# Summing bias-weighted weight rows with ScalarE and accumulating DMAs at the start of an attention block

**Profile.** The page is one execution under the profiler, slowest core; times in us unless marked ns, Lnnn a source line. Parts: engine busy times, 40 slices in busy tenths (PEclk is TensorE's granted clock), DMA queues, the critical chain, the costliest instruction groups (busy, mean ns, idle before and its releaser), DMA issues.

```text
span 2150.9 us, 23339 instructions
## 1 busy us (share of the span) xinstructions
PE 2127.5 (99%) x9400; PEld 1761.4 (82%) x9400; DVE 1387.8 (65%) x1966; ACT 793.9 (37%) x1165; POOL 304.5 (14%) x117
## 2 busy tenths in 40 slices
PE   6999999999999999999999999999999999999999
PEld 5888888888888888888888888888888888888887
DVE  8574675747658476674756757477573765847555
ACT  3351524415244261433514335152441614326141
POOL 4111110101102011120111101111020111201110
PEclk8999999999999999999999999999999999999999
DMA  3101020010200102001010100102001020010101
GB/s 120 40 11 69 1 79 1 20 59 1 79 1 30 50 1 79 1 35 44 10 69 0 61 19 15 64 1 79 1 20 59 1 79 1 30 50 1 40 0 40
DMA packets 30491, 72.94 MB, mean 34 GB/s; under 512 B 3504, under 2 KB 3760, under 8 KB 30384
## 3 DMA queue, kind: packets, MB, share of 16 engines
q1 hardware_dynamic: 30384, 71.46, 9.1%
HBM read 37.89 MB, written 33.55 MB: 33 GB/s over the span
## 4 chain that ended last, share of the span: by engine, by line
PE 98%; DVE 1%; issue 0%; DMA 0%; SPq 0%; ACT 0%; DVEq 0%
PE ring L167 33%; PE ring L168 32%; PE ring L169 32%; DVE p_lo L465 0%; DVE stats L487 0%; DMA xs<-wq 0%; DVE xs L551 0%; DVE run_max L474 0%; PE small L201 0%; DVE g_lo L480 0%; PE small L197 0%; DVE h_lo L520 0%; SPq L136 0%; ACT p_hi L305 0%; DVE h_bias L515 0%
## 5 line engine op out<-in xcount | busy, mean ns | idle before, releaser
L167 PE MATMUL ring<-h_hi,tv_hi 128*128 128x512 f32 x1024 | 399.8, 390 | 0.0
L169 PE MATMUL ring<-h_hi,tv_lo 128*128 128x512 f32 x1024 | 398.6, 389 | 0.0
L168 PE MATMUL ring<-h_lo,tv_hi 128*128 128x512 f32 x1024 | 398.5, 389 | 0.0
L167 PE MATMUL ring<-p_hi,tv_hi 128*128 128x512 f32 x1024 | 398.3, 389 | 0.0
L168 PE MATMUL ring<-p_lo,tv_hi 128*128 128x512 f32 x1024 | 398.3, 389 | 0.0
L169 PE MATMUL ring<-p_hi,tv_lo 128*128 128x512 f32 x1024 | 398.3, 389 | 0.0
L365 ACT ACTIVATE tv_hi<-ring,t_bias 128x512 fp32r<-128x512 f32 x128 | 88.3, 690 | 667.5 <-PE ring L169 667.5
L344 ACT ACTIVATE stage<-ring,keybias 128x512 f32<-128x512 f32 x256 | 173.4, 684 | 282.8 <-PE ring L169 282.8
L349 ACT ACTIVATE stage<-stage 128x512 f32<-128x512 f32 x256 | 161.5, 631 | 200.8 <-DVE stage L613 200.8
L592 DVE SCALAR_TENSOR_TENSOR tv_lo<-ring,t_bias,tv_hi 128x512 fp32r<-128x512 f32 x128 | 95.8, 750 | 202.8 <-ACT tv_hi L365 202.8
L608 DVE TENSOR_TENSOR run_max<-run_max,stage 128x512 f32<-128x512 f32 x192 | 132.4, 690 | 144.9 <-ACT stage L344 143.2
(11 more groups left out here) (96 smaller groups left out, 2964.5 us busy)
## 6 DMA issues: line engine op xcount, KB each, us to landing
xs<-x_in SPq DMA_DIRECT2D x64, 512.0 KB, 5.8
out<-xs SPq DMA_DIRECT2D x128, 256.0 KB, 2.0
xs<-wk SPq DMA_DIRECT2D x4, 256.0 KB, 3.9
xs<-wq SPq DMA_DIRECT2D x4, 256.0 KB, 4.8
stage<-wv SPq DMA_DIRECT2D x4, 256.0 KB, 8.2
stage<-wo_t SPq DMA_DIRECT2D x4, 256.0 KB, 8.5
avg<-block_avg SPq DMA_DIRECT2D x1, 64.0 KB, 8.1
eye<-ident SPq DMA_DIRECT2D x1, 64.0 KB, 8.7
```

What stands on the lines that cost most here:

```text
L167: nc.tensor.matmul(ps_out, st_hi, m_hi, start=first, stop=False)
L168: nc.tensor.matmul(ps_out, st_hi, m_lo, start=False, stop=False)
L169: return nc.tensor.matmul(ps_out, st_lo, m_hi, start=False, stop=last)
```

**Starting point.**

| what | value |
|---|---|
| median of the runs | 2152.97 us |
| profiled execution, its own time | 2152.89 us |
| its span | 2150.9 us |
| TensorE matmul (PE) | 2127.5 us, 99% |
| VectorE (DVE) | 1387.8 us, 65% |
| ScalarE (ACT) | 793.9 us, 37% |
| GpSimd (POOL) | 304.5 us, 14% |
| granted TensorE clock, mean | 0.997 |

**Computes.**

```python
# x: (16, 512, 32, 32) float32; 32 groups of 16 channels
h = group_norm(x, gn_w, gn_b)                    # mean and variance over 16 channels x 1024 pixels
qkv = einsum('oc,bcn->bon', qkv_w, h) + qkv_b    # 1536 x 512 weights, bias per output channel
q, k, v = split(qkv, 3, axis=1)
attn = softmax(einsum('bcn,bcm->bnm', q, k) / sqrt(512), axis=-1)
o = einsum('bnm,bcm->bcn', attn, v)
out = x + einsum('oc,bcn->bon', out_w, o) + out_b
```

**Patch.** The three vectors are no longer built by VectorE and GpSimd in buffers of their own. ScalarE multiplies the raw weight rows in place by their bias; DMAs issued by GpSimd with an accumulate operation then add the rows of step 0 to those of step 2, of step 1 to step 3, and of 2 to 3, so that the sum stands where the last rows were. The group mean's matmul moves into the last step of the first product, the variance's between the two products, and the matmuls of the first two vectors into the last step of the second product. Of the four tiles of image 0's full h, VectorE writes two and ScalarE two; the last of these waits until TensorE has read the vectors. The order of VectorE's instructions changes with it.

```diff
--- before.py
+++ after.py
@@ -77,8 +77,8 @@
 
         raw = [xs[:, 1, :, :].rearrange("p k n -> p (k n)").rearrange("p (k n) -> p k n", k=MT), stage]
         w_hi, w_lo = ([t[:, w, :, :] for w in range(2)] for t in (p_hi, p_lo))
-        weighted = [run_max, all_max, run_sum]
-        chunk = all_sum
+
+        weighted = [raw[0][:, 2 * CT - 2, :], raw[0][:, 2 * CT - 1, :], raw[1][:, 2 * CT - 1, :]]
 
 
         later_full = stage[:, :, :].rearrange("p m n -> p (m n)").rearrange("p (k n) -> p k n", k=CT)
@@ -97,8 +97,10 @@
         s_ones, s_half, s_warm = sem("ones_set"), sem("minus_half_set"), sem("elementwise_ready")
         s_whi = [sem(f"weights{w}_hi_done") for w in range(2)]
         s_wlo = [sem(f"weights{w}_lo_done") for w in range(2)]
-        s_weighted = [sem(f"rows_weighted{v}") for v in range(3)]
-        s_chunk = [None] + [sem(f"chunk_weighted{v}") for v in (1, 2)]
+        s_rows = [sem(f"rows_weighted{w}") for w in range(2)]
+        s_even, s_odd, s_rows_sum = ([sem(f"{n}{w}") for w in range(2)]
+                                     for n in ("even_rows_added", "odd_rows_added", "rows_summed"))
+        s_first = [sem(f"first_h_full{k}") for k in range(CT)]
         s_prod = [sem(f"product{w}_done") for w in range(2)]
         s_prod_hi = [sem(f"product{w}_hi_done") for w in range(2)]
         s_prod_lo = [sem(f"product{w}_lo_done") for w in range(2)]
@@ -186,7 +188,7 @@
                     pe.wait_ge(s_result, b * 8 + j - A0 + 1)
 
             def weight_vector(v, dst):
-                pe.wait_ge(s_weighted[v], CT)
+                pe.wait_ge(s_rows_sum[v // 2], DMA)
                 for i in range(CT):
                     a = nc.tensor.matmul(dst[:, i:i + 1], weighted[v][:, i * P:(i + 1) * P], ones[:, :],
                                          start=True, stop=True)
@@ -200,7 +202,7 @@
                 pe.wait_ge(s_norm, n * NORM + 4)
                 nc.tensor.matmul(ps_var, avg[:, :], spread[:, :], start=True, stop=True).then_inc(s_var, 1)
 
-            def product_step(w, k, dst):
+            def product_step(w, k, dst, between=None):
 
                 pe.wait_ge(s_wlo[w], k + 1)
                 for i in range(CT):
@@ -208,25 +210,30 @@
                     if w == 1 and k == 0 and i == CT - 1:
 
                         pe.wait_ge(s_prod_lo[0], 1)
+                    if i == 2 and between:
+                        between()
                     a = three(dst(i), w_hi[w][:, 2 * k, cs], w_lo[w][:, 2 * k, cs], w_hi[w][:, 2 * k + 1, :],
                               w_lo[w][:, 2 * k + 1, :], k == 0, k == CT - 1)
                     if k == CT - 1:
                         a.then_inc(s_prod[w], 1)
 
-
-            for k in range(CT):
-                product_step(0, k, lambda i: ring[:, i, :])
-            pe.wait_ge(s_avg, DMA)
-            group_mean(0)
-            product_step(1, 0, lambda i: bank(i - CT))
+            def first_mean():
+                pe.wait_ge(s_avg, DMA)
+                group_mean(0)
+
+            def first_vectors():
+
+                pe.wait_ge(s_norm, 5)
+                pe.wait_ge(s_ones, 1)
+                weight_vector(0, ps_kd)
+                weight_vector(1, ps_tb)
+
+
+            for k in range(CT):
+                product_step(0, k, lambda i: ring[:, i, :], first_mean if k == CT - 1 else None)
             group_var(0)
-            for k in range(1, CT):
-                product_step(1, k, lambda i: bank(i - CT))
-
-            pe.wait_ge(s_norm, 5)
-            pe.wait_ge(s_ones, 1)
-            weight_vector(0, ps_kd)
-            weight_vector(1, ps_tb)
+            for k in range(CT):
+                product_step(1, k, lambda i: bank(i - CT), first_vectors if k == CT - 1 else None)
 
             def t_units(b):
                 for j in range(NB * CT):
@@ -317,8 +324,26 @@
                 nc.scalar.activation(h_full(n)[:, k, :], xs[:, n % 2, k, :], ACT.Identity, bias=h_bias[:, k:k + 1],
                                      scale=h_scale[:, k:k + 1]).then_inc(s_hf, 1)
 
+            def weighted_rows(w, sides, k):
+                act.wait_ge(s_wlo[w], k + 1)
+                for side, bias in sides:
+                    rows = raw[w][:, 2 * k + side, :]
+                    nc.scalar.activation(rows, rows, ACT.Identity,
+                                         scale=col[:, bias + k:bias + k + 1]).then_inc(s_rows[w], 1)
+
+            def first_full(k):
+
+                act.wait_ge(s_rows_sum[0], DMA)
+                if k == CT - 1:
+                    act.wait_ge(s_vec, 2)
+                nc.scalar.activation(h_full(0)[:, k, :], xs[:, 0, k, :], ACT.Identity, bias=h_bias[:, k:k + 1],
+                                     scale=h_scale[:, k:k + 1]).then_inc(s_first[k], 1)
+
             for k in range(CT):
                 weight_part(0, k)
+            act.wait_ge(s_col, DMA)
+            for k in (0, 2, 1, 3):
+                weighted_rows(0, ((0, BQ), (1, BK)), k)
             for k in range(CT):
                 weight_part(1, k)
             for i in range(CT):
@@ -326,6 +351,10 @@
             act.wait_ge(s_norm, NORM)
             for k in range(CT):
                 h_part(0, k)
+            first_full(2)
+            first_full(3)
+            for k in (0, 2, 1, 3):
+                weighted_rows(1, ((1, BV),), k)
             for i in range(CT):
                 product_part(1, i, u_hi, bank(i - CT))
             act.wait_ge(s_vec_sb, 2)
@@ -340,7 +369,7 @@
                     act.wait_ge(s_kb, b + 1)
                     if b == 0:
 
-                        act.wait_ge(s_weighted[2], CT)
+                        act.wait_ge(s_vec, 3)
                 nc.scalar.activation(stage[:, m, :], bank(u), ACT.Identity,
                                      bias=keybias[:, m:m + 1]).then_inc(s_copied, 1)
 
@@ -396,17 +425,22 @@
             pool.wait_ge(s_half, 1)
 
             nc.gpsimd.tensor_tensor(rstd[:, :], minus_half[:, :], minus_half[:, :], ALU.add).then_inc(s_warm, 1)
-            def weighted_rows(v, w, side, bias, k):
-                pool.wait_ge(s_w[w][k], 2 * DMA)
-                rows, by = raw[w][:, 2 * k + side, :], col[:, bias + k:bias + k + 1].to_broadcast([P, C])
-                if k == 0:
-                    nc.gpsimd.tensor_tensor(weighted[v][:, :], rows, by, ALU.mult).then_inc(s_weighted[v], 1)
-                else:
-                    pool.wait_ge(s_weighted[v], k)
-                    nc.gpsimd.tensor_tensor(chunk[:, :], rows, by, ALU.mult).then_inc(s_chunk[v], 1)
-                    pool.wait_ge(s_chunk[v], k)
-                    nc.gpsimd.tensor_tensor(weighted[v][:, :], weighted[v][:, :], chunk[:, :],
-                                            ALU.add).then_inc(s_weighted[v], 1)
+            def rows(w, k):
+
+                return raw[w][:, 2 * k + w:2 * k + 2, :]
+
+            def add_rows(w):
+
+                sides = 2 - w
+                pool.wait_ge(s_rows[w], 2 * sides)
+                nc.gpsimd.dma_start(rows(w, 2), rows(w, 0), accum_op=ALU.add).then_inc(s_even[w], DMA)
+                pool.wait_ge(s_rows[w], 4 * sides)
+                nc.gpsimd.dma_start(rows(w, 3), rows(w, 1), accum_op=ALU.add).then_inc(s_odd[w], DMA)
+
+            def sum_rows(w):
+                pool.wait_ge(s_even[w], DMA)
+                pool.wait_ge(s_odd[w], DMA)
+                nc.gpsimd.dma_start(rows(w, 3), rows(w, 2), accum_op=ALU.add).then_inc(s_rows_sum[w], DMA)
 
             def inverse_deviation(n):
                 if n == 0:
@@ -414,12 +448,11 @@
                 pool.wait_ge(s_norm, n * NORM + 5)
                 nc.gpsimd.tensor_tensor(rstd[:, :], veps[:, :], minus_half[:, :], ALU.pow).then_inc(s_rstd, 1)
 
-            pool.wait_ge(s_col, DMA)
-            for k in range(CT):
-                weighted_rows(1, 0, 1, BK, k)
+            add_rows(0)
             inverse_deviation(0)
-            for k in range(CT):
-                weighted_rows(2, 1, 1, BV, k)
+            sum_rows(0)
+            add_rows(1)
+            sum_rows(1)
 
             def key_dot_all(b):
                 lone_wait(pool, s_dot, (b + 1) * CT)
@@ -465,16 +498,6 @@
                 nc.vector.tensor_tensor(w_lo[w][:, here, :], raw[w][:, here, :], w_hi[w][:, here, :].bitcast(FP32),
                                         ALU.subtract).then_inc(s_wlo[w], 1)
 
-            def weighted_rows(k):
-                rows, by = raw[0][:, 2 * k, :], col[:, BQ + k:BQ + k + 1]
-                if k == 0:
-                    a = nc.vector.tensor_scalar(weighted[0][:, :], rows, by, None, ALU.mult)
-                else:
-                    dve.wait_ge(s_weighted[0], k)
-                    a = nc.vector.scalar_tensor_tensor(weighted[0][:, :], rows, by, weighted[0][:, :], ALU.mult,
-                                                       ALU.add)
-                a.then_inc(s_weighted[0], 1)
-
             def product_rest(w, i, dst_lo, dst_hi, src):
                 dve.wait_ge(s_prod_hi[w], i + 1)
```

(30 more changed lines are left out.)

**After the run.** About level: a run takes 0.27% less time than it did.

The changed kernel takes 2147.61 us (median of ten runs, 2146.73 to 2148.36) against 2153.82 us (2151.29 to 2156.78) for the kernel before, measured beside it: a ratio of 0.9973, 95% interval 0.9964 to 0.9983. It is faster by 6.2 us in the medians and by 4.3 us in the spans of the two profiled executions (2150.9 and 2146.6 us): the profiled execution of the changed kernel was the slowest of its ten (2148.36 us), and that of the kernel before (2152.89 us) lies 0.9 us under the median.

The account below looks back on a forecast made before the run. TensorE was taken to bound the kernel nearly everywhere (99% busy), VectorE its start. T units at about 40 instead of 47.2 us (7 us) and no low clock (2 us) sum to 9 us: 2144 us, between 2138 and 2149.

Parts of the forecast that it names:

- the earlier T units: Start of image 0: the first T unit begins at about 40 instead of 47.2 us, a gain of 7 us.
- the low clock that went: Behind TensorE's 8.7 us gap at the start: 12 matmuls in 4 us instead of 20; without this, 2 us are won.
- the contention only ahead of the statistics: Beside GpSimd's multiplies, VectorE's four weight remainders took 6.8 us, against 4.7 us for the same four later.
- the four passes' 5.5 us: VectorE's work on image 0's full h: 5.5 us, written in the prediction beside two of the four passes, together.
- The statistics end at 17 us: VectorE's start: without three row additions (3.8 us), a multiply (0.5 us) and GpSimd's multiplies, statistics end about 5 us earlier.
- The DMAs delay the value weights by 2 to 3 us: Start-up loads: 512 KB accumulating DMAs delay value weights 2 to 3 us; last weight remainders near 34, second product ends near 39.
- Two of the four full-h passes move to ScalarE: Image 0's full h: two passes, 5.5 us together, leave VectorE for ScalarE, which was idle for 9.4 us there.
- The sum: Start of image 0: 7 us from the first T unit's earlier start plus 2 us without low clock, 9 us.
- The way to a slower kernel: Start: an accumulating DMA takes over 15 us, full h and the vectors come late, 2160 us; chance of slower 0.05.

**Why the kernel became faster, and by less than the start gained.**

The forecast was 2144 us, a gain of 9 us, within 2138 to 2149; measured were 2147.61 us and a gain of 6.2 us in the medians (4.3 us in the traces). The direction and the place were right: the start changed, and behind the first few score matmuls both kernels run the same. The two terms of the sum came out near their forecast, 6.2 us for 7 by the earlier T units and 1.8 us for 2 by the low clock that went, though the first by another path than forecast. A third term was missing, 3.6 us given back where the scores begin.

**The main cause of the gain is that GpSimd no longer weights and adds rows beside VectorE's work on h; ending the part of that contention which lay behind the statistics was, alone, worth as much as the whole change.** In the kernel before, VectorE's chain set the start of the T units (47.2 us). GpSimd weighted rows beside it until 41 us, and a pass over full h took 1.5 to 1.6 instead of 0.8 us, a remainder of h 2.3 instead of 1.2. With six of GpSimd's operations for the third vector left out of the kernel before, and nothing else, it took 2146.8 us against 2152.45 (0.9969, interval 0.9956 to 0.9981) and the T units began at 42.8 us; the whole change measured 0.9973 and 41.0 us. The forecast saw the contention only ahead of the statistics (it put 6.8 against 4.7 us for the weight remainders) and not in the work on h, where 4.4 us of the start lay. It also gave the four passes' 5.5 us as if two of them took it.

**"The statistics end at 17 us"** was right: they ended at 16.7 us instead of 22.1, and the variance was read at 20.9 us instead of 28.6. Taking the variance early, alone, in the kernel before gave 0.9994 (0.9985 to 1.0003), not told from no change: GpSimd's additions then began earlier and slowed VectorE there, and the T units began 1.7 us earlier in the trace.

**"The DMAs delay the value weights by 2 to 3 us"** was too small, and its way into the T units was not seen. The last weight pair was rounded at 25.5 us instead of 20.8, 4.7 us later. The forecast looked at when its remainder would be ready (34 us, which held), but in ScalarE's program the hi parts of the first product stood behind that pair. VectorE waited for them until 27.1 us and TensorE until 27.8 us, and 12 matmuls then ran at the lower clock. From there TensorE was busy without a gap into the T units at 41.0 us. The forecast had VectorE as the bound, the second product ending near 39 us and the T units starting at about 40. VectorE was through with the first product's remainders at 37.4 us, and the second product, which ended at 41.0 us after that wait and the low clock, set the start. That the start came within about 1 us of the forecast is in part luck. Without the adding DMAs of the query and key rows the kernel took 2141.8 us (0.9943 of before, 0.9928 to 0.9957); with them, and only the hi parts put ahead of the last pair, 2143.0 us (0.9949, 0.9934 to 0.9963).

**"Two of the four full-h passes move to ScalarE"** was booked as a relief and was a cost. With both put back on VectorE the changed kernel took 2144.9 us instead of 2147.6 (0.9964 and 0.9973 of before, intervals overlapping; the span is 3.5 us shorter), with the T units at 41.3 us, nearly as in the changed kernel, because the last pass held ScalarE for 4.6 us in front of work that others needed.

**The sum ended at the first T unit, and that was the step that failed.** It took all behind it as fixed. An earlier start of T brings the scores nearer to the chain of the key bias: dot on VectorE, all-reduce on GpSimd (6.2 us), key bias, and behind it in VectorE's program the remainders of T. That chain had come late by itself: the third vector's DMAs stood in front of GpSimd's two all-reduces, and in front of the first of these, a small one, lay a further 6.1 us without an instruction, which before the change had passed at 41 to 47 us while nobody waited for GpSimd. So the large all-reduce began at 55.3 us, though its input was there at 50.8, and VectorE stood still until 55.5 us for the small one. TensorE waited 2.0 us at 63.8 us and then ran eight matmuls at the lower clock; together 3.6 us of the 7.9 us won were given back. With the small all-reduce moved ahead of those DMAs this wait was gone, and the kernel took 2145.1 us (0.9959 of before, 0.9945 to 0.9974), with a span 2.8 us shorter than the changed kernel's.

**The way to a slower kernel**, an adding DMA of over 15 us, did not happen: the two of 512 KB beside the loads landed in 8.7 and 9.4 us, the third, behind the loads, in 4.5 us.

What stays open: the medians of the before kernel differ by 1.4 us between sets of runs, so the order of the variants above among each other rests on their traces, one execution each, where it is closer than that. The traces account for 4.3 us of the gain and not for the whole 6.2 us of the medians. How much of the gain the additions moved away ahead of the statistics would bring alone was not measured.

**What to carry to other kernels.**

When a start-up chain is shortened, follow the next chain that ends at the new, earlier time, through each engine's program order: a wait put into one engine's list (a tile that must wait for another engine, a load that comes late) holds all that stands behind it, related or not. Before an engine's instructions are counted as its cost, see whether their mean time is that of the same instruction elsewhere in the trace; here VectorE's eight operations over h took 12.5 us, and 7.9 us without GpSimd's additions beside them. A one-off cost without an instruction, such as that before GpSimd's first all-reduce, should be taken where the engine is idle.

**What the runs showed of the hardware that was not expected.**

- A tiny VectorE operation on 128x4 elements took 0.15 to 0.17 us alone and 0.95 to 0.99 us beside GpSimd's multiplies (h_scale and h_bias in the kernel before). The 0.8 us more are about what an operation on 128x1024 elements lost (0.7 and 1.1 us), so here the slowing went by the instruction and not by the byte.
- GpSimd suffers too: its 128x512 multiply took 1.04 us beside VectorE's statistics and up to 1.84 us beside VectorE's remainders of weights and of h.
- In the changed kernel GpSimd's own time to issue an adding DMA was 0.85 to 1.18 us, for 512 KB as for 256 KB.
- The 5.8 to 6.2 us before the first all-reduce came once in each of the eight traces, at whichever all-reduce was first.
